# Attention scores in eight 32x64 tiles over four shared banks, values one tick later, q and k copied out together

**Profiler page.** The page is one execution under the profiler, slowest core; times in us unless marked ns, Lnnn a source line. Parts: engine busy times, 40 slices in busy tenths (PEclk is TensorE's granted clock), DMA queues, the critical chain, the costliest instruction groups (busy, mean ns, idle before and its releaser), DMA issues. The chain is left out here.

```text
span 2898.9 us, 147349 instructions; the slowest of 8 cores (2867.0 to 2898.9 us)
## 1 busy us (share of the span) xinstructions
PE 2764.8 (95%) x64006; PEld 2057.9 (71%) x64006; DVE 2141.3 (74%) x2871; ACT 1969.3 (68%) x5092; POOL 1463.6 (50%) x2052
## 2 busy tenths in 40 slices
PE   8997999999999999999999999999999999988875
PEld 1116787877777877788777777877777877867532
DVE  8985777777778777788777777777777877860443
ACT  5655777777777777777777777777777777760200
POOL 0003555666666666666666666666666666650000
PEclk8888889999999999999999999999999999995655
DMA  9992212111111111111122222222222222117499
GB/s 304 338 321 100 79 64 79 64 64 64 64 64 64 64 64 64 64 64 64 64 78 93 93 93 93 93 93 92 93 93 92 93 92 92 49 52 261 156 329 327
DMA packets 68440, 331.09 MB, mean 114 GB/s; under 512 B 26132, under 2 KB 27028, under 8 KB 31448
## 3 DMA queue, kind: packets, MB, share of 16 engines
q1 hardware_dynamic: 67800, 321.66, 31.9%
HBM read 254.26 MB, written 67.37 MB: 111 GB/s over the span
## 5 line engine op out<-in xcount | busy, mean ns | idle before, releaser
L825 POOL TENSOR_SCALAR k_heads<-k_sb,head_mask 128x256 f32<-128x256 f32 x1024 | 477.0, 478 | 906.8 <-ACT k_sb L685 906.8
L650 ACT ACTIVATE probs<-turn_bank 128x512 f32<-128x512 f32 x1024 | 557.2, 595 | 199.9 <-PE turn_bank L545 187.7
L737 DVE TENSOR_REDUCE peak<-score_banks 128x16 f32<-128x1024 f32 x512 | 622.4, 1216 | 24.9 <-PE score_banks L529 24.1
L741 DVE TENSOR_TENSOR shifted<-score_banks,peak 128x1024 f32<-128x1024 f32 x512 | 626.9, 1224 | 17.5
L529 PEld LDWEIGHTS score_banks<-k_heads,q_sb 32*64 32x64 f32 x16384 | 448.9, 133 | 195.9 <-issue 194.8
L529 PE MATMUL score_banks<-k_heads,q_sb 32*64 32x128 f32 x16384 | 576.6, 276 | 6.0 <-DVE shifted L741 3.2
L676 ACT ACTIVATE v_diag<-yv_bank 64x128 f32<-64x128 f32 x2048 | 554.3, 271 | 26.4 <-PE yv_bank L514 8.4
L545 PE MATMUL turn_bank<-ident,shifted 128*128 128x128 f32 x4096 | 564.9, 281 | 0.0
L545 PEld LDWEIGHTS turn_bank<-ident,shifted 128*128 128x128 f32 x4096 | 442.7, 141 | 89.3 <-issue 89.2
L780 DVE TENSOR_TENSOR xs<-qk_banks,xs 128x256 f32<-128x256 f32 x512 | 217.4, 425 | 314.4 <-ACT k_sb L685 271.8
L859 POOL TENSOR_TENSOR shared<-shared,mod_cur 128x512 f32<-128x512 f32 x256 | 325.4, 1272 | 231.5 <-DVE sum_sq L805 231.5
(11 more groups left out here) (120 smaller groups left out, 2572.8 us busy)
## 6 DMA issues: line engine op xcount, KB each, us to landing
p_x<-in_x SPq DMA_DIRECT2D x64, 1024.0 KB, 7.1
shared<-in_x_t SPq DMA_DIRECT2D x64, 1024.0 KB, 5.0
xs<-in_x SPq DMA_DIRECT2D x64, 1024.0 KB, 5.1
x<-xs SPq DMA_DIRECT2D x28, 1024.0 KB, 4.4
shared<-x SPq DMA_DIRECT2D x16, 1024.0 KB, 17.1
out<-xs SPq DMA_DIRECT2D x16, 1024.0 KB, 18.4
out<-shared SPq DMA_DIRECT2D x16, 1024.0 KB, 18.6
xs<-x SPq DMA_DIRECT2D x12, 1024.0 KB, 16.5
```

What stands on the lines that cost most here:

```text
L650: nc.scalar.activation(probs[:, t % 2, UP * u:UP * u + UP].rearrange("p a g h n -> p (a g h n)"), turn_bank[u][:], ACT.Exp)\
L737: nc.vector.tensor_reduce(peak[:, t % 2, :], rows, axis=AX.X, op=ALU.max).then_inc(peak_ok, 1)
L741: nc.vector.tensor_tensor(shifted[:, t % 2].rearrange("p g w h n -> p (g w h) n"), rows, peak[:, t % 2, :].unsqueeze(2).to_broadcast([P, C ...
L825: last = nc.gpsimd.tensor_scalar(k_heads[:, c % 4, :, :, h, :].rearrange("p o w n -> p (o w) n"), k_sb[:, c % 2].rearrange("p o w n -> p ( ...
```

**Timings so far.**

| | before |
|---|---|
| time, median of 3 runs | 2889.43 us (2884.98 to 2889.82) |
| profiled execution, time and span of its slowest core | 2900.72 us, 2898.9 us |
| busy share of the span: TensorE, VectorE, ScalarE, GpSimd | 95%, 74%, 68%, 50% |
| TensorE busy in 1500 to 2000 us, granted clock | 494.59 of 500 us, 1.00 |
| VectorE, ScalarE, GpSimd busy in 1500 to 2000 us | 396.59, 388.58, 314.43 us |
| ticks in 1000 to 2000 us | 220 |
| a tick without width transform, value projection to value projection | 1504.15 to 1508.50: 4.35 us |

**Reference program.**

```python
x = vid.reshape(t, nh, PS, nw, PS, c).transpose(0, 1, 3, 2, 4, 5).reshape(t * nh * nw, PS * PS, c)
x = x + modulator[None]                       # vid is _gn(x), PS = 8
q, k, v = split(einsum('bnc,dc->bnd', x, w_qkv) + b_qkv, 3)      # 64 tokens, 4 heads of 16
q = q * scale
attn = softmax(einsum('bhnd,bhmd->bhnm', q, k), axis=-1)
out = einsum('bhnm,bhmd->bhnd', attn, v)
out = einsum('bnc,dc->bnd', out, w_proj) + b_proj
x = x + out
# second layer: x + irfft2(modes of rfft2(_gn(x)) times complex weights)
```

**Patch.**

- The score matmuls keep their shapes (32 rows, 64 columns) and number, but go to eight positions of the array in place of four, and their results to four banks in place of two. A bank holds scores in its first 256 columns.
- The transposes write into the first two of these same banks, all 512 columns; the exponentials read them there. There is no separate bank for transposes any more.
- The maxima and their subtraction are taken in two halves of 512 elements each, with the normalisation between them. A transpose of chunk c-3 now waits for the first half of chunk c-2; the scores of a chunk wait for both halves of the one before and for the exponentials of the one before that.
- TensorE's tick has the transposes near its end, and the values of chunk c-4 in place of c-3. The width transform moves from ticks 0 and 4 to 2 and 6.
- q and k are moved out of PSUM by one ScalarE instruction with the bias of q; GpSimd adds the difference of the biases to k as it masks the heads. VectorE's copy of q is gone.

```diff
@@ -334,13 +334,16 @@
     CONSTS = 8 * 16
-    ZEROED = 5
+    ZEROED = 6
     SET_STEPS = 5
@@ -348,14 +351,13 @@
         xt = shared[:, 0:XT * WP * N].rearrange("p (s w n) -> p s w n", s=XT, n=N)
-        q_sb = sb("q_sb", [P, 4, 2, 2, N])
-        k_sb = sb("k_sb", [P, 2, 2, 2, N])
+        qk_sb = sb("qk_sb", [P, 4, 2, 2, 2, N])
         k_heads = sb("k_heads", [P, 4, 2, 2, 2, N])
...
         ones_diag = sb("ones_diag", [P, 2, HD])
-        peak = sb("peak", [P, 2, CH * NH])
-        shifted = sb("shifted", [P, 2, 2, CH, 2, N])
-        probs = sb("probs", [P, 2, CH, 2, 2, N])
+        peak = sb("peak", [P, 2, 2, 2, CH])
+        shifted = sb("shifted", [P, 2, 2, 2, 2, 2, N])
+        probs = sb("probs", [P, 2, 2, 2, 2, 2, N])
         log_sum = sb("log_sum", [P, 2, CH, N])
...
@@ -400,11 +401,11 @@
         def ended(c):
-            return (-2, c - 3) if c >= 3 else (-3, c + 5)
+            return (-2, c - 5) if c >= 5 else (-3, c + 3)
         def folding(c):
-            return (-2, c // 2 - 2) if c >= 5 else (-3, c // 2 + 2)
+            return (-2, 0) if c == 7 else (-3, (c + 1) // 2)
         def halves(lo, hi):
...
@@ -505,9 +507,9 @@
                 wait_item(pe, vd_ok, s, -1, NC, c)
-                if c == 1:
+                if c == 3:
                     wait_item(pe, y_ok, s, -3, 2, 1)
-                if c == 5:
+                if c == 7:
                     wait_item(pe, y_ok, s, -3, 2, 2)
@@ -519,31 +521,33 @@
                 wait_item(pe, kh_ok, s, -1, NC, t + 1)
-                wait_item(pe, q_ok, s, -1, NC, t + 1)
-                wait_item(pe, shift_ok, s, -1, NC, t)
-                for pair in range(CH):
-                    for half in range(2):
-                        for g in range(2):
-                            rows = slice(64 * half + 32 * g, 64 * half + 32 * g + 32)
-                            o = 512 * g + P * pair
-                            last = nc.tensor.matmul(score_banks[64 * half:64 * half + 64, o:o + P],
-                                                    q_sb[rows, t % 4, pair % 2, pair // 2, :],
-                                                    k_heads[rows, t % 4, pair % 2, pair // 2].rearrange("p h n -> p (h n)"),
-                                                    start=True, stop=True)
+                wait_item(pe, qk_ok, s, -1, NC, t + 1)
+                wait_item(pe, shift_ok, s, -1, 2 * NC, 2 * t)
+                wait_item(pe, probs_ok, s, -1, NU, UN * (t - 1))
+                for twin in range(UP):
+                    for odd in range(2):
+                        for half in range(2):
+                            for g in range(2):
+                                rows = slice(64 * half + 32 * g, 64 * half + 32 * g + 32)
+                                to, o = 64 * (half ^ odd), 512 * (2 * half + g) + P * twin
+                                last = nc.tensor.matmul(score_banks[to:to + 64, o:o + P],
+                                                        qk_sb[rows, t % 4, odd, 0, twin, :],
+                                                        k_heads[rows, t % 4, odd, twin].rearrange("p h n -> p (h n)"),
+                                                        start=True, stop=True)
                 last.then_inc(score_ps, 1)
             def turn(s, t):
...
-                wait_item(pe, shift_ok, s, -1, NC, t + 1)
+                wait_item(pe, shift_ok, s, -1, 2 * NC, 2 * t + (3 if live(s, -1, t + 1) else 2))
                 for u in range(UN):
                     wait_item(pe, probs_ok, s, -1, NU, UN * t + u - 1)
-                    for j in range(UP):
+                    for twin in range(UP):
                         for g in range(2):
-                            o = (2 * j + g) * P
-                            last = nc.tensor.transpose(turn_bank[u][:, o:o + P],
-                                                       shifted[:, t % 2, g, UP * u + j].rearrange("p h n -> p (h n)"),
+                            o = 512 * u + (2 * twin + g) * P
+                            last = nc.tensor.transpose(score_banks[:, o:o + P],
+                                                       shifted[:, t % 2, u, g, twin].rearrange("p h n -> p (h n)"),
                                                        ident[:])
...
@@ -578,8 +582,8 @@
                 wait_item(pe, fold_ok, s, -3, NG, 2 * half + 2)
-                if live(s, -1, 4 * half):
-                    wait_item(pe, vd_ok, s, -1, NC, 4 * half + 1)
+                if live(s, -1, 4 * half + 2):
+                    wait_item(pe, vd_ok, s, -1, NC, 4 * half + 3)
                 wait_item(pe, y_ok, s, -3, 2, half)
...
@@ -611,12 +615,12 @@
             def tick(s, c):
                 scores(s, c - 2)
-                turn(s, c - 3)
-                project_v(s, c)
                 project_out(s, c)
                 project_qk(s, c)
-                values(s, c - 3)
-                if c in (0, 4):
+                project_v(s, c)
+                turn(s, c - 3)
+                values(s, c - 4)
+                if c in (2, 6):
                     width_transform(s, c // 4)
@@ -647,7 +651,7 @@
                     wait_item(act, value_ps, s, -1, NC, t - 1)
-                    nc.scalar.activation(probs[:, t % 2, UP * u:UP * u + UP].rearrange("p a g h n -> p (a g h n)"), turn_bank[u][:], ACT.Exp)\
+                    nc.scalar.activation(probs[:, t % 2, u].rearrange("p w g a n -> p (w g a n)"), score_banks[:, 512 * u:512 * u + 512], ACT.Exp)\
                         .then_inc(probs_ok, 1)
             def inverse_sums(s, t):
@@ -676,14 +680,15 @@
-            def move_k(s, t):
+            def move_qk(s, t):
                 if not live(s, -1, t):
...
-                wait_item(act, q_ok, s, -1, NC, t + 1)
-                wait_item(act, kh_ok, s, -1, NC, t - 1)
-                nc.scalar.activation(k_sb[:, t % 2].rearrange("p o w n -> p o (w n)"), halves(P, 2 * P), ACT.Identity,
-                                     bias=b_in[:, 1:2]).then_inc(k_ok, 1)
+                wait_item(act, qk_ps, s, -1, NC, t + 1)
+                wait_item(act, kh_ok, s, -1, NC, t - 3)
+                wait_item(act, score_ps, s, -1, NC, t - 3)
+                nc.scalar.activation(qk_sb[:, t % 4].rearrange("p o i w n -> p o (i w n)"), halves(0, 2 * P), ACT.Identity,
+                                     bias=b_q[:, 0:1]).then_inc(qk_ok, 1)
             def square(s, c):
@@ -706,14 +711,14 @@
             def tick(s, c):
+                move_qk(s, c)
+                exponentials(s, c - 3)
+                spread_v(s, c)
+                inverse_sums(s, c - 4)
+                if c in (2, 6):
+                    move_modes(s, c // 4)
                 if c % 2 == 1:
                     square(s, c)
-                exponentials(s, c - 3)
-                spread_v(s, c)
-                move_k(s, c)
-                inverse_sums(s, c - 3)
-                if c in (0, 4):
-                    move_modes(s, c // 4)
@@ -728,18 +733,18 @@
         def _(dve):
-            def less_maximum(s, t):
+            def less_maximum(s, t, half):
                 if not live(s, -1, t):
...
                 wait_item(dve, score_ps, s, -1, NC, t + 1)
-                rows = score_banks[:].rearrange("p (a n) -> p a n", n=N)
-                nc.vector.tensor_reduce(peak[:, t % 2, :], rows, axis=AX.X, op=ALU.max).then_inc(peak_ok, 1)
-
-                wait_item(dve, peak_ok, s, -1, NC, t + 1)
+                rows = score_banks[:, 1024 * half:1024 * half + 1024].rearrange("p (g a n) -> p g a n", g=2, n=N)[:, :, 0:CH]
+                nc.vector.tensor_reduce(peak[:, t % 2, half], rows, axis=AX.X, op=ALU.max).then_inc(peak_ok, 1)
+
+                wait_item(dve, peak_ok, s, -1, 2 * NC, 2 * t + half + 1)
                 wait_item(dve, turn_ps, s, -1, NU, UN * (t - 1))
-                nc.vector.tensor_tensor(shifted[:, t % 2].rearrange("p g w h n -> p (g w h) n"), rows,
-                                        peak[:, t % 2, :].unsqueeze(2).to_broadcast([P, CH * NH, N]),
+                nc.vector.tensor_tensor(shifted[:, t % 2, half].rearrange("p g w h n -> p g (w h) n"), rows,
+                                        peak[:, t % 2, half].unsqueeze(3).to_broadcast([P, 2, CH, N]),
                                         ALU.subtract).then_inc(shift_ok, 1)
             def normalise(s, t):
...
@@ -781,10 +777,10 @@
             def tick(s, c):
-                less_maximum(s, c - 2)
-                move_q(s, c)
+                less_maximum(s, c - 2, 0)
+                normalise(s, c - 5)
+                less_maximum(s, c - 2, 1)
                 residual(s, c)
-                normalise(s, c - 3)
...
@@ -820,11 +818,10 @@
                 wait_item_apart(pool, score_ps, s, -1, NC, c - 3, passed)
-                wait_item_apart(pool, k_ok, s, -1, NC, c + 1, passed)
+                wait_item_apart(pool, qk_ok, s, -1, NC, c + 1, passed)
                 for h in range(2):
```

(35 more changed lines are left out.)

**Predicted.** TensorE was taken to bound the long middle stage. A strip went from 36.4 us to 8 x 4.2 + 2 x (0.78 + 0.85) = 36.9 us, about +35 us over 64 strips: 2925 us, range 2840 to 3010.

**Effect.** Change in run time: +6.2%.

| | before | after |
|---|---|---|
| time, median of 4 runs | 2889.62 us (2884.98 to 2895.16) | 3072.49 us (3070.09 to 3072.89) |
| ratio | 1 | 1.0625, 95% interval 1.0608 to 1.0641 |
| profiled execution: time, span of the slowest core | 2900.72, 2898.9 us | 3070.09, 3068.3 us |
| busy share of the span: TensorE, VectorE, ScalarE, GpSimd | 95%, 74%, 68%, 50% | 88%, 65%, 69%, 51% |
| ticks in 1000 to 2000 us (subtractions / ticks) | 220 | 407 halves: 203.5 |

The kernel became 183 us slower, 6.25%. Every engine but ScalarE and GpSimd is busy for less time than before, so the time went into waiting.

The account below looks back on a forecast made before the run.

Parts of the forecast that it names:

- The width ticks: Two in eight ticks: the width transform waits for this tick's four v copies, standing 0.8 to 0.9 us.
- The shorter scores: Score matmuls: eight tiles side by side shrink their 1.10 us span by about 0.35 us, to 0.75 us.
- The front half of the tick: Scores to transposes: two VectorE instructions take 1.4 us, so transposes start 2.25 us after the scores.
- the gain of a plain tick: Tick without the width transform: falls from 4.35 to about 4.2 us, net.
- TensorE's idle time: Between scores and transposes: about 2.05 us of other work against a 2.25 us wait, so 0.2 us idle.
- the sentence that nothing else binds TensorE in the attention pass: Long middle stage: TensorE bounds it, busy 98.9% with almost no gap between groups; nothing else binds.
- The rival forecast: Scores issue faster, DVE halves return sooner: 4.05 us ticks hide part of the width wait, about 2845 us; faster 0.31.

**Why the prediction was wrong.**

The prediction was 2925 us, with a range from 2840 to 3010 us, and slower as the likelier side. Slower was right; 3072.49 us lies 62 us beyond the range.

**The main cause of the measured outcome is the width transform's wait for ScalarE's four copies of v.** The copies stand behind the exponentials in ScalarE's list, and these stand behind transposes that now come late in the tick. The step from TensorE's last sum matmul to the first matmul of the width transform grew from 0.20 to 1.15 us, a tick with the width transform from 4.813 to 5.753 us, and the 128 such ticks make 120 us of the 176 us by which the attention pass grew. The second part, 65 us, is TensorE standing still in the middle of a group until its next 256 instructions have been fetched, called a halt here: on average 27 us of halts per core in 2000 us before, 75 us after. The remaining ticks gained 8 us. All of this is read from the traces of the two kernels; no run isolates a part of it.

**The width ticks were right, in mechanism and nearly in size.** The forecast had two of the eight ticks of a strip stand 0.85 us longer for the v copies; measured were 0.94 us. This term alone carries the right direction.

**The shorter scores were right and gave more than forecast.** Eight tiles at work in place of four were to shorten the scores by 0.35 us; their span fell from 1.10 to 0.69 us. The Trainium skill's page "TensorEngine Tiling (Array Packing)", section "Tiling Modes", lists 32x64 as a form with eight independent tiles; by the 0.41 us saved, the trace agrees.

**The front half of the tick was right.** The transposes, which now wait for half of the scores to be reduced and subtracted, were to start 2.25 us after the scores, with 1.4 us of it for two VectorE instructions on 512 elements; they start at 2.27 us (median), and in the tick from 1505.99 us on the two take 1.42 us (1506.79 to 1508.21).

**The first step that failed is the gain of a plain tick, one without the width transform: 4.2 us were forecast, 4.35 us measured (mean without halts; median 4.31 us).** Over 512 ticks the 0.15 us are 77 us. The forecast took 0.35 us off for the scores and put 0.2 us back for TensorE's idle time. The loads of the scores did shrink by 0.41 us (0.86 to 0.45 us), but the pauses between the groups' loads, added up over a plain tick from their medians, grew by 0.37 us, from 0.67 to 1.05 us. Most of it, 0.33 us, lies where the transposes and the v projection meet, two groups of the same tile shape: before, the loads of the v projection followed at once, overlapping by 0.03 us, and now the transposes come second and wait 0.30 us for VectorE. The other 0.05 us are changes of tile shape in the new order. Along the chain of the tick, 1.95 us were left from the transposes to the next scores; it takes 2.04 us (median), with a pause of 0.17 us where the tile shape changes from transposes to values and 0.41 us before the scores. So the new waits took back nearly all that eight tiles gave.

**The second step that failed is the sentence that nothing else binds TensorE in the attention pass: it put halts for instructions at nothing.** The kernel before already halted in 5% of its ticks, and the forecast had that inside the cost of the width tick, without naming it (0.78 us over a plain tick, where 4.813 - 4.375 = 0.44 us is measured without halts). That it could grow was not considered. After the change a halt falls in 14% of the ticks, and this growth is the 65 us above. Why the fetches come later stays open; the traces show that they do, and that most halts come beside a 1 MB transfer.

**The two misses together make the distance.** For a strip the forecast had 36.9 us, measured are 8 x 4.895 = 39.16 us; the 2.3 us are 1.2 us of plain tick and 1.5 us of halts, less 2 x (1.63 - 1.40) = 0.5 us by which the width ticks, with the old halts inside, had been put too far above a plain one. With only one of the two misses the time would have been, by these figures, 2995 or 3007 us, just inside the range. The forecast's own sum, 36.9 less 36.4 us over 64 strips, is 32 us and not 35 us, which changes nothing.

**The rival forecast, ticks of 4.05 us and 2845 us in all, did not come.** VectorE's halves took 0.69 us each, as forecast, and the scores were faster than assumed, but a plain tick is held by the line of scores, first half of VectorE's work, transposes and values: 2.27 + 2.04 us.

**What to carry to other kernels.**

When work is put later in one engine's list, follow what stands behind it in the other engines' lists: here the transposes' new place delayed the exponentials, these the v copies, and these, once in four ticks, TensorE itself. A shorter group pays only as far as nothing new waits for it within the same tick; two engines that used to work on different chunks, and now take turns on one, can give the gain back, as here. A kernel with some 250 TensorE instructions in 4.4 us leans on its instruction fetch: look in the timeline for pauses within a group, and whether they lie 256 instructions apart.

**What the runs showed of the hardware that was not expected.**

- A fetch of 16 KB of instructions takes about 1.0 us on the queue (median 0.99 us before, 1.02 us after), and TensorE goes on 1.3 to 1.6 us after it has landed; where a halt came beside a 1 MB load or store, the fetch had started up to 5 us behind the previous place. The longest halt, from matmul to matmul, is 3.6 us.
- A long halt can be followed by a slower clock. On the slowest core of the changed kernel the granted clock fell from its upper level (2.4 GHz) to the lower (1.2 GHz) 13 times between 480 and 2480 us, for 51 us in all; on the slowest core of the kernel before it did not once in this stretch. Over all cores it fell 70 times after and 4 times before, and ahead of nearly each fall TensorE had paused for 1.5 to 3.6 us. Not every such halt brings one: of the halts of over 1.5 us, 67 of 149 had a fall close by after the change, 4 of 64 before it. The ticks with a slow stretch cost 1 to 1.3 us beyond their halt, some 21 us on that core and 13 us on the average core, which is part of the 65 us above. The number of falls does not by itself order the cores: the two with the fewest (4 each) took 3029.2 and 3057.5 us, the one with 13 took 3068.3 us.
- In both traces TensorE's loads pause for 0.17 us where the tile shape changes from 32x64 to 128x128 or to 64x64, from 64x64 to 128x128 or to 128x32, and from 128x128 to 128x32, and for 0.12 us from 128x128 to 64x64. Between groups of 64x64, and between the two groups of the values, there is no pause. The Trainium skill's "TensorEngine Tiling (Array Packing)", section "Tiling Modes", says that a change of mode drains the engine; the trace agrees, with the 0.12 to 0.17 us. From the sums, whose moving operands have 256 columns, to the scores the pause is 0.41 us, from the width transform, with 128 columns, to the same scores 0.20 us.
